# A graph attention kernel: the first chunk's projections two at a time, and another order ahead of the loop

### What does this kernel compute?

```python
h = maximum(layernorm(x), 0)                       # (1500, 64)
feats = einsum('bnf,hfo->bhno', h, kernel)
f_self = einsum('bnf,hfd->hbnd', h, attention_kernel)
f_other = einsum('bnf,hfd->hbdn', h, attention_kernel_2)
scores = einsum('hbnd,hbdm->hbnm', f_self, f_other)
masked = leaky_relu(a * scores, 0.2) / 4 + where(a == 0, -1e9, 0)
attn = softmax(masked) * (a != 0)
out = x + relu(einsum('bhnm,bhmo->bhno', attn, feats) + bias)
```

### What does the change do?

Chunk 0's hT is held twice, on rows 0 to 63 and 64 to 127 (`normed_twice`, so the transposes yield both copies at once). The "self" weights of the four early products stand on the first half of the rows and the "other" weights on the second, so a product of each side uses half of TensorE's rows; the zero padding of weights and hT goes. The order of the four is now self 0, other 0, other 1, self 1, and the one that TensorE corrects itself (`take_off`) is other 1, third, ahead of the first scores. ScalarE loads the table of the exponential ahead of reading hT, and takes the four squares of chunk 2 ahead of the copies. The weights come in four DMAs; the first chunk of adjacency comes in one DMA by itself, and the rest of the adjacency only after x and the weights. The first mask comes after the split of chunk 1's hT, `norm_eps(2)` behind the second step of the loop, and 10 warm-up matmuls are left of 13. Two of GpSimd's operations with a scalar get a second multiplication by 1. Left out below: the declaration of semaphores, the banks' waits with the new order, and a scale in the general path.

```diff
@@ -67,7 +67,7 @@
 SUM_LAG, TURN_LAG = 2, 3
-WARM, WARM_HT = 13, 2
+WARM, WARM_HT = 10, 2
 FIRST_BANK = 5
@@ -125,6 +125,7 @@
         normed = sb("normed", [P, TILES, F], f32)
+        normed_twice = sb("normed_twice", [P, JT, 2, F], f32)
         positive = sb("positive", [P, CHUNKS - 1, JT, F], f32)
@@ -271,7 +272,9 @@
 
-        EARLY = [(side, pr) for pr in range(PAIRS) for side in (SELF, OTHER)]
+        EARLY = [(SELF, 0), (OTHER, 0), (OTHER, 1), (SELF, 1)]
+        TAKEN = EARLY.index((OTHER, 1))
+        STACKED = [n for n in range(len(EARLY)) if n != TAKEN]
 
@@ -406,7 +409,11 @@
             sp.dma_start(x_flat[:, per:], x[:, per:]).then_inc(x_loaded[1], 16)
-            for g in range(ADJ_RING):
+            sp.dma_start(adj_f[:, 0, 0:CN], adj_t[0][:, 0:CN]).then_inc(adj_first, 16)
+            sp.wait_ge(x_loaded[1], 16)
+            sp.wait_ge(w_stacked, 32)
+            sp.dma_start(adj_f[:, 0, CN:], adj_t[0][:, CN:]).then_inc(adj_loaded[0], 16)
+            for g in range(1, ADJ_RING):
                 sp.dma_start(adj_f[:, g, :], adj_t[g]).then_inc(adj_loaded[g], 16)
@@ -468,11 +475,6 @@
 
-
-            nc.gpsimd.memset(w_sb[F:, 0:PLAIN], 0.0).then_inc(pad_made, 1)
-            nc.gpsimd.memset(hT[F:, :], 0.0).then_inc(pad_made, 1)
-            pool.wait_ge(pad_made, 2)
-
             def rstd_of(k):
@@ -480,8 +482,7 @@
                 late = w_sb[:, PLAIN:]
-                pool.wait_ge(w_loaded, 16)
-                pool.wait_ge(w_stacked, 16)
+                pool.wait_ge(w_stacked, 32)
                 nc.gpsimd.tensor_scalar(w_kept[:, :], late, CLIP, -CLIP, ALU.min, ALU.max).then_inc(w_parted, 1)
@@ -514,7 +515,8 @@
                 pool.wait_ge(proj_copied, k)
-                nc.gpsimd.tensor_scalar(high[:, BLOCKS + k - 1, :], proj_sb[:, k - 1, :], 1.0, None, ALU.mult)\
+                nc.gpsimd.tensor_scalar(high[:, BLOCKS + k - 1, :], proj_sb[:, k - 1, :], 1.0, 1.0, ALU.mult,
+                                        ALU.mult)\
                   .then_inc(high_late[k - 1], 1)
@@ -522,13 +524,15 @@
                 pool.wait_ge(spread_in[k - 1][SELF], 16 * 4)
-                nc.gpsimd.tensor_scalar(self_4k[:, k, :, :], self_k[:, k, :, :], 4.0, None, ALU.mult)\
+                nc.gpsimd.tensor_scalar(self_4k[:, k, :, :], self_k[:, k, :, :], 4.0, 1.0, ALU.mult, ALU.mult)\
                   .then_inc(times_4_late, 1)
...
                 g, m = divmod(u, JT)
-                if m == 0:
+                if u == 0:
+                    pool.wait_ge(adj_first, 16)
+                elif m == 0 or u == 1:
                     pool.wait_ge(adj_loaded[g], 16)
@@ -605,9 +609,9 @@
             rstd_of(1)
-            make_mask(0)
             scale_late(1)
             part_late(1)
+            make_mask(0)
             make_mask(1)
@@ -645,7 +649,7 @@
                 if k == 0:
-                    nc.scalar.activation(hT[0:F, :], bank_of(("hT", k))[0:F, 0:CN], ACT.Relu, scale=SCALE)\
+                    nc.scalar.activation(hT[:, :], bank_of(("hT", k))[:, 0:CN], ACT.Relu, scale=SCALE)\
                       .then_inc(hT_made, 1)
@@ -704,8 +708,11 @@
 
-            act.dma_start(w_sb[0:F, :], w).then_inc(w_loaded, 16)
-            act.dma_start(w_sb[F:, PLAIN:], w[:, PLAIN:]).then_inc(w_stacked, 16)
+            for side in (SELF, OTHER):
+                blocks = slice(PLAIN // 2 * side, PLAIN // 2 * side + PLAIN // 2)
+                act.dma_start(w_sb[rows(side), blocks], w[:, blocks]).then_inc(w_loaded, 16)
+            for copy in range(2):
+                act.dma_start(w_sb[rows(copy), PLAIN:], w[:, PLAIN:]).then_inc(w_stacked, 16)
             act.wait_ge(eps_made, 1)
@@ -715,15 +722,16 @@
             nc.scalar.activation(std[:, :], var_s[:, 0:JT], ACT.Sqrt, scale=1.0 / F, bias=eps[:, :]).then_inc(std_made, 1)
-            read_hT(0)
             act.wait_ge(table_primed, 1)
             nc.scalar.activation(primed[:, :], eps[0:1, :], ACT.Exp).then_inc(table_primed, 1)
+            read_hT(0)
+            for j in range(JT):
+                square_tile(2 * JT + j)
             for n in range(len(EARLY)):
...
                 read_high(n, bank_of(("early", n)))
-                square_tile(2 * JT + n)
             act.wait_ge(taken_off, 1)
-            nc.scalar.activation(other_k[:, 0, 1, :], bank_of(("early", len(EARLY) - 1))[:, 0:CN], ACT.Copy)\
+            nc.scalar.activation(other_k[:, 0, 1, :], bank_of(("early", TAKEN))[:, 0:CN], ACT.Copy)\
               .then_inc(stacked_a, 1)
@@ -803,8 +811,9 @@
                 dve.wait_ge(rstd_made, 1)
-                nc.vector.tensor_tensor(normed[:, t, :], centred[:, t, :],
-                                        rstd[:, t].unsqueeze(2).to_broadcast([P, JT, F]), ALU.mult)\
+                twice = [P, JT, 2, F]
+                nc.vector.tensor_tensor(normed_twice[:, :, :, :], centred[:, t, :].unsqueeze(2).to_broadcast(twice),
+                                        rstd[:, t].unsqueeze(2).unsqueeze(3).to_broadcast(twice), ALU.mult)\
                   .then_inc(normed_made, 1)
@@ -816,7 +825,7 @@
             def early_times_4(pr):
-                dve.wait_ge(stacked, EARLY.index((SELF, pr)) + 1)
+                dve.wait_ge(stacked, STACKED.index(EARLY.index((SELF, pr))) + 1)
                 nc.vector.tensor_scalar(self_4k[:, 0, pr, :], self_k[:, 0, pr, :], 4.0, None, ALU.mult)\
@@ -911,13 +920,14 @@
             early_times_4(0)
-            stack(2)
+            stack(EARLY.index((SELF, 1)))
             early_times_4(1)
-            norm_eps(2)
             for i in range(STEPS):
...
                 relu_mask(i)
+                if i == 1:
+                    norm_eps(2)
                 if i >= CHUNK_STEPS and i % CHUNK_STEPS == TURN_LAG:
@@ -989,7 +999,8 @@
                     if k == 0:
-                        ins = nc.tensor.transpose(bank_of(("hT", k))[0:F, tile(j)], normed[:, j, :], ident[0:P, 0:P])
+                        ins = nc.tensor.transpose(bank_of(("hT", k))[:, tile(j)],
+                                                  normed_twice[:, j, :, :].rearrange("p a f -> p (a f)"), ident[0:P, 0:P])
                     else:
@@ -998,7 +1009,8 @@
                 first = 128 * (PAIRS * side + pr)
-                return mm(bank_of(("early", n))[:, 0:CN], w_sb[:, first:first + 128], hT[:, :], start=True, stop=True)
+                return mm(bank_of(("early", n))[:, 0:CN], w_sb[rows(side), first:first + 128], hT[rows(side), :],
+                          start=True, stop=True)
 
@@ -1070,7 +1082,7 @@
                 if i < PAIRS:
-                    pe.wait_ge(stacked, 2 + i)
+                    pe.wait_ge(stacked, len(STACKED) - 1 + i)
                     if i == 1:
@@ -1115,16 +1127,16 @@
                 mm(acc_of(0), warm[:, 0:128], warm[:, :], start=True, stop=True)
-            pe.wait_ge(w_loaded, 16)
-            pe.wait_ge(pad_made, 2)
+            pe.wait_ge(w_loaded, 32)
             pe.wait_ge(hT_made, 1)
...
                 make_early(n).then_inc(early_made, 1)
+            pe.wait_ge(take_off_made, 1)
+            pe.wait_ge(high_made, TAKEN + 1)
+            mm(bank_of(("early", TAKEN))[:, 0:CN], take_off[:, :], high[:, TAKEN, :],
+               start=False, stop=True, skip_group_check=True).then_inc(taken_off, 1)
             first_scores(0)
-            pe.wait_ge(take_off_made, 1)
-            pe.wait_ge(high_made, len(EARLY))
-            mm(bank_of(("early", len(EARLY) - 1))[:, 0:CN], take_off[:, :], high[:, len(EARLY) - 1, :],
-               start=False, stop=True, skip_group_check=True).then_inc(taken_off, 1)
+            pe.wait_ge(w_stacked, 32)
             make_feats(0).then_inc(early_made, 1)
```

More of the change, by code:

```diff
@@ L182, in gat_program @@
         spans_loaded = sem("spans_loaded")
+        adj_first = sem("adj_first")
         adj_loaded = [sem("adj_loaded_%d" % n) for n in range(GROUPS)]
@@ L186, in gat_program @@
         warm_made = sem("warm_made")
-        pad_made = sem("pad_made")
         const_v = sem("const_v")
@@ L365, in bank_free @@
                 eng.wait_ge(exp_made, 2 * last[1] + last[2] + 1)
-            elif last == ("early", len(EARLY) - 1):
+            elif last == ("early", TAKEN):
                 eng.wait_ge(stacked_a, 1)
             elif last[0] == "early":
-                eng.wait_ge(stacked, last[1] + 1)
+                eng.wait_ge(stacked, STACKED.index(last[1]) + 1)
             elif last[0] == "hT":
@@ L741, in _ @@
                 all_stored(act)
-                nc.scalar.activation(g_hT[:, cols(0)], hT[:, :], ACT.Copy, scale=1.0 / SCALE).then_inc(g_hT_made, 1)
+                nc.scalar.activation(g_hT[:, cols(0)], hT[:, :], ACT.Copy, scale=0.5 / SCALE).then_inc(g_hT_made, 1)
                 for k in range(1, CHUNKS):
```

### What does the profiler show before the change?

One profiled execution on the slowest core, in us unless ns is written; L12 is line 12 of the kernel. 1 busy time (PEld: TensorE's weight loads), 2 busy tenths in 40 slices (PEclk: granted clock), 3 DMA queues, 4 the chain that ended last, 5 costly groups with the idle time before them and its releaser, 6 DMA issues.

```text
span 111.8 us, 2610 instructions; the slowest of 8 cores (110.0 to 111.8 us)
## 1 busy us (share of the span) xinstructions
PE 98.9 (88%) x941; PEld 34.3 (31%) x941; DVE 95.9 (86%) x118; ACT 88.6 (79%) x174; POOL 67.4 (60%) x105
## 2 busy tenths in 40 slices
PE   5959889999999999999999999999999999998200
PEld 2324424332433333333333333333333333333000
DVE  3588996888869999999999999999999999993800
ACT  2449757998969999997899999999889999997100
POOL 6356916990899959989899999981982000000500
PEclk9999967999999999999999999999999999999965
DMA  2999970325733789663081000001001000000020
GB/s 38 238 279 323 323 247 29 72 64 117 309 92 95 229 301 292 283 243 129 0 298 75 0 0 0 6 0 47 3 6 47 0 0 6 0 3 0 0 62 0
DMA packets 4034, 11.89 MB, mean 106 GB/s; under 512 B 818, under 2 KB 2546, under 8 KB 4018
## 3 DMA queue, kind: packets, MB, share of 16 engines
q1 hardware_dynamic: 3714, 11.40, 31.9%
q10 hardware_dynamic: 304, 0.30, 1.4%
HBM read 10.27 MB, written 0.39 MB: 95 GB/s over the span
## 4 chain that ended last, share of the span: by engine, by line
PE 69%; DVE 9%; ACT 7%; issue 4%; POOL 3%; DMA 3%; DVEq 0%; ACTq 0%
PE ring_ps L1055 34%; PE ring_ps L1105 32%; ACT probs L691 3%; DMA x_sb<-x 3%; DVE ring_ps L847 2%; POOL high L517 1%; DVE self_k L815 1%; ACT L720 1%; POOL low L520 1%; DVE turned L864 1%; PE ring_ps L1004 1%; DVE other_k L815 1%; PE ring_ps L1005 1%; ACT probs L698 1%; PE ring_ps L992 1%
## 5 line engine op out<-in xcount | busy, mean ns | idle before, releaser
L691 ACT ACTIVATE probs<-ring_ps 125x500 f32<-125x500 f32 x142 | 75.9, 585 | 7.0 <-PE ring_ps L1055 3.4
L847 DVE SCALAR_TENSOR_TENSOR ring_ps<-ring_ps,mask 125x1000 f32<-125x1000 f32 x62 | 70.5, 1200 | 3.7 <-PE ring_ps L1055 2.3
L1105 PE MATMUL ring_ps<-probs,feats 125*32 125x256 f32 (+1 forms) x576 | 45.3, 386 | 0.8 <-ACT probs L691 0.4
L1055 PE MATMUL ring_ps<-self_k,other_k 64*125 64x500 f16 (+1 forms) x146 | 31.2, 426 | 0.7 <-DVE ring_ps L847 0.7
L1055 PE MATMUL ring_ps<-self_4k,other_k 64*125 64x500 f16 (+1 forms) x146 | 28.1, 380 | 0.9 <-DVE self_4k L820 0.4
L533 POOL TENSOR_SCALAR mask<-adj_f 125x500 bf16<-125x500 f32 x36 | 21.1, 608 | 2.1 <-DMA adj_f<-adj_t 1.3
L1105 PEld LDWEIGHTS ring_ps<-probs,feats 125*32 125x32 f32 x576 | 11.4, 107 | 25.4 <-issue 14.6
L1055 PEld LDWEIGHTS ring_ps<-self_k,other_k 64*125 64x125 f16 x146 | 9.7, 130 | 29.7 <-DVE ring_ps L847 23.1
L599 POOL TENSOR_TENSOR res<-res,bias_sp 128x128 f32<-128x128 f32 x1 | 0.5, 452 | 19.4 <-DVE res L880 19.4
L1055 PEld LDWEIGHTS ring_ps<-self_4k,other_k 64*125 64x125 f16 x146 | 11.1, 133 | 3.4 <-ACT probs L691 1.5
L853 DVE SCALAR_TENSOR_TENSOR ring_ps<-ring_ps,mask 125x500 f32<-125x500 f32 x18 | 11.4, 680 | 0.1
(11 more groups left out here) (105 smaller groups left out, 65.2 us busy)
## 6 DMA issues: line engine op xcount, KB each, us to landing
adj_f<-adj_t SPq DMA_DIRECT2D x9, 1000.0 KB, 6.8
x_sp<-x_spans SPq DMA_DIRECT2D x1, 384.0 KB, 13.4
x_sb<-x SPq DMA_DIRECT2D x1, 256.0 KB, 4.8
out<-res SPq DMA_DIRECT2D x2, 128.0 KB, 1.7
other_k<-high SPq DMA_DIRECT2D x4, 62.5 KB, 2.1
other_k<-low SPq DMA_DIRECT2D x4, 62.5 KB, 2.6
self_k<-high SPq DMA_DIRECT2D x4, 62.5 KB, 2.1
self_k<-low SPq DMA_DIRECT2D x4, 62.5 KB, 2.0
```

The lines of the kernel that those rows point to most:

```text
L691: nc.scalar.activation(probs[:, i % RING, hh, :], bank_of(("score", i, hh))[0:P, 0:CN], ACT.Exp, scale=EXP_SCALE).then_inc(exp_made, 1)
L847: ins = nc.vector.scalar_tensor_tensor(both, both, 0.0, mask[:, i // PAIRS, :].unsqueeze(1).to_broadcast([P, 2, CN]), ALU.max, ALU.add)
L1055: ins = mm(bank_of(("score", i, 2 * half + hh))[0:P, part], other_k[rows(hh), m // JT, pr, tile(m % JT)], moving[rows(hh), c, pr, part], s ...
L1105: ins = mm(acc_of(c)[32 * h:32 * h + OC, part], feats[:, m, h, :], probs[:, (PAIRS * u + pr) % RING, hh, part], start=m == 0 and half == 0 ...
```

### How fast was the old version?

| | |
|---|---|
| time, median of 3 (range) | 112.66 us (112.51 to 113.1) |
| time of the profiled execution | 113.54 us |
| its span, slowest core (core 6) | 111.8 us |
| spans of the 8 cores | 110.5, 110.0, 110.7, 110.0, 110.6, 110.0, 111.8, 110.1 us |
| busy share: PE, DVE, ACT, POOL | 88%, 86%, 79%, 60% |
| busy VectorE, 14 to 20 / 20 to 26 / 26 to 33 us | 5.06 of 6 / 5.13 of 6 / 5.03 of 7 us |
| busy VectorE, 33 to 60 us / 60 to 100 us | 27.00 of 27 / 39.96 of 40 us |
| granted TensorE clock of core 6, 8 to 14 / 14 to 20 / 20 to 26 us | 1.00 / 0.72 / 1.00 |
| granted clock over the span, cores 0 to 7 | 0.976, 0.989, 0.987, 0.987, 0.983, 0.987, 0.964, 0.979 |
| four masked steps in a row on core 1, from 13.19 us | 4.51 us |
| `sums`, `centred`, `normed` of 256 columns / `centred` of 512 | 0.42 each / 0.69 us |
| a square in `square_tile`, from one start to the next instruction | 0.34 us |
| scores of step 12 (from `self_4k`) end / chain ahead of them | 31.16 us / `high` 28.42 + 1.49, `low` 29.99 + 1.13, mask 31.12 + 0.58 |

### What did the forecast say?

A start-up chain, then the supply of masks, were taken to bound the kernel where the change acts; afterwards VectorE and TensorE are full. 0.3 + 0.6 = 0.9 us off 112.66 gave 111.8 us, range 110.9 to 113.0.

### Did it help?

New time over old: 0.9886, so faster.

| | before | after |
|---|---|---|
| time, median of 20 (range) | 112.62 us (112.15 to 115.42) | 111.72 us (110.65 to 112.19) |
| ratio | | 0.9886, 95% interval 0.9858 to 0.9914 |
| profiled execution: time, span of the slowest core | 113.54, 111.8 us | 110.74, 109.0 us |
| fastest core of the profiled execution | 110.0 us | 106.2 us |

The kernel became 1.1% faster by the ratio (about 1.3 us); the medians of all executions lie 0.9 us apart. The last row says more: in the profiled executions the fastest core gained 3.8 us, the median time hardly a quarter of that. In every execution the time is the slowest core's span and about 1.7 us (110.74 − 109.0, 113.54 − 111.8), so the question is what the slowest core does that the fastest doesn't.

The account below looks back on a forecast made before the run.

Parts of the forecast that it names:

- its sum: Whole kernel: 0.3 us at the start plus 0.6 us at GpSimd, 0.9 us off 112.66, so 111.8 us.
- the strongest way to the other side: TensorE: fewer warm-up matmuls and shorter projections leave it idle, its clock falls on more cores, 113.3 us; slower 0.14.
- The projections: TensorE's start: eight passes in 3.59 us, six passes' time left, 2.7 us; earns little as ScalarE sets the pace.
- The start, 0.3 us: Ahead of the loop: with the small var_e step behind two loop steps, first masked step about 0.3 us earlier.
- The table load: ScalarE's start: 1.28 us between hT and the first copy moves into its wait for the transposes, costing nothing.
- the copies: ScalarE's start: they run back to back at 0.59 us and end near 12.2 instead of 12.4.
- GpSimd, 0.6 us: Two late projections: copy from 1,484 ns to about 0.6 us, 0.9 less each; 0.6 of the second's 0.9 kept.

### Why the prediction came true, and why not by its own sum

The measured cause is another than the one forecast. The forecast was 111.8 us and 111.72 was measured, but its sum (0.3 us at the start and 0.6 us at GpSimd) is not where the 0.9 us came from. That the number came out is luck: a gain of over 3 us and a loss of over 2 us, neither of them in the sum, left about what was forecast.

- **Not seen: the branch at the end, the main cause of the gain.** TensorE's program ends with a jump over the general path. Before, it took 3.97 to 4.37 us on each core, after all results were made; after, 0.41. Three warm-up matmuls fewer (idle ones ahead of the real work) did that: the kernel before with 10 warm-up matmuls instead of 13 and nothing else has the branch of 0.41 us and takes 110.56 us instead of 112.83. Three matmuls of one column put into the changed kernel bring the 4 us back. The profile before held the hint: core 1's last arithmetic instruction starts at 104.67 us, its span is 110.0. Of the 3.6 us the span kept 3.15, as a store lands meanwhile. The Trainium skill, "Runtime: NRT & Kernel Launch", Instruction fetch mechanics, says that a taken branch whose target isn't among the instructions already held waits for a fetch. The trace agrees that there is such a wait (3.99 against 0.41 us for the same branch); that it is a fetch, and from which place on it comes, no run here shows.
- **Not weighed: the parts of the change against each other.** The warm-up's number alone has the ratio 0.9778 (0.9718 to 0.9838), the whole change 0.9886 (0.9858 to 0.9914), so all the rest together costs about 1%. With 13 warm-up matmuls in both kernels the rest costs 1.5% (ratio 1.0145, 1.0077 to 1.0212).
- **Seen as the strongest way to the other side, and too small: the clock.** I forecast 113.3 us should the other side win: fewer warm-up matmuls and shorter projections leave TensorE idle, and its clock falls on more cores. It happens in each execution: 39 of 104 cores have a mean granted clock under 0.957 and a median span of 109.2 us, against 106.5 for cores at 0.985 or more. That is 2.7 us, twice the 1.3 us read from one core of the profile before. The cause is TensorE's idle time behind the projections: on a core that lost its clock TensorE works 0.44 us of 2 from 10 to 12 us where it worked 1.58 before, and then runs at half clock, 1.2 GHz. I had also blamed the shorter warm-up; with 13 warm-up matmuls in the changed kernel the clock fell on more cores, 26 of 32, and it took 114.68 us. With six idle matmuls in that time 6 of 64 cores lost it, against 15 of 32 of a kernel that has three matmuls of one column behind its warm-up instead (8 of 80 against 42 of 80 over all executions). The Trainium skill, "TensorE: Matmul & The Clock Gate", Part 1, says that "the default state is throttled, and activity releases the throttle"; by that rule the filling should help, and the trace agrees.
- **The projections.** I took six of the eight passes' time, 2.7 us; it was 1.95, nearly all of the overlap. As forecast that earned little, since ScalarE sets the pace. That it would cost the clock stood among the ways to the other side, not in the sum.
- **The start, 0.3 us: wrong, about 0.** The table load vanished from the path as forecast, and the copies ended at 11.1 us, earlier than the 12.2 forecast. But the first masked step starts at 13.2 to 13.35 us on the cores whose projections took 1.95 us, and at 13.5 to 14.1 on the others; before it was 12.3 to 13.8, median 13.2. By the trace GpSimd's new order was the missing term, though no run puts it back: mask 0 comes behind the split of chunk 1's hT, and VectorE waits 0.57 us for it.
- **GpSimd, 0.6 us: right in mechanism, a little small.** The copy fell from 1,484 to 608 ns, and the wait for the mask went. From the first masked step to step 12 a core with a full clock took 16.39 us instead of 17.40; with the second operation taken out again it was 17.23, so 0.8 of the 1.0 was gone (one core of one execution each). The time shows none of it, 111.42 without and 111.72 with it, because the slowest core is mostly one that lost its clock.

The sum as it should have been: 3.15 us from the branch and 0.5 us from the work are 3.65 us on a core that keeps its clock (110.0 to 106.4 us, medians of such cores in the two profiles). The slowest core lay 0.9 us behind such cores before (medians 110.6 and 109.7, and on another chip 111.1 and 110.2) and 3.2 us after (109.7 and 106.5), so 2.3 us go to the clock and 1.35 us are left; the ratio 0.9886 is 1.3 us. Without the branch the change would have made the kernel slower: with three matmuls of one column, which lengthen the branch again, the ratio is 1.0097 (1.0037 to 1.0158).

### What carries over to other kernels?

Compare the time of the last arithmetic instruction with the end of the span, and ask for the branches by their lines: 4 us stood there that no busy row showed, and three matmuls more or fewer decided it. Run the parts of a change alone: here the smallest, one number, took 2.3 us off by itself, and the rest gave back a part of it. An experiment that adds or drops instructions needs the branch read beside its time, or its time says nothing of the work. Where some cores lose the clock in each execution, the time is that of an unlucky core: judge a change on cores with the same clock, and before making TensorE's work shorter look at what it does until its next work.

### What I had not expected of the hardware

- The same branch, with the same `branch_hint` in the program, takes 411 to 416 ns or 3,849 to 4,431 ns, by three matmuls ahead of it; it was of one kind on all eight cores of each kernel.
- A GpSimd tensor-scalar with one operation took 1,486 ns for 500 columns from f32 to f16, and 608 with a second multiplication by 1; for 1,000 columns of f16 2,710 and 1,030.
- Matmuls in f32 on the two halves of the rows overlap almost wholly: eight passes of 500 columns in 1.95 us on half the rows, in 3.59 on all.
- A shorter warm-up alone cost some cores 2 us (108.6 and 108.3 against 106.3 us on the kernel before with 10 warm-up matmuls); in the changed kernel the projections of four of eight cores took longer (2.84 us instead of 1.95 on core 1, by their durations at half clock in part), and these cores ended within 0.6 us of the best one.
